# Output projection per head in token order, with the softmax reciprocal applied per token while adding

## The chip, the cores and the metric

The kernel runs on one core of one Trainium2 chip. The metric is the device time of one execution in microseconds (us): the median over several runs.

## The reference, cut to what matters

One transformer layer over 1024 tokens of width 256: causal attention with 16 heads of 128, then a mixture of 16 experts (2 per token) and a shared expert, each followed by a layer norm. What is computed in the attention:

```python
q, k, v = x @ w_aq, x @ w_ak, x @ w_av      # per head; q and k are rotated (rope)
s = q @ k.T / 128 ; s = s - 1e30 * (i < j)
p = softmax(s)
o = p @ v
r = sum over heads of o @ w_ao
x = layernorm(x + r)                        # then the experts
```

All matmuls in float32 accuracy: each operand is held as a high part and a low part (the rest), and one product is three matmuls (`three`, lines 79 to 83).

## The kernel before

All engines walk the same list of steps (`attend_walk`, line 116): 16 heads f of 8 steps i, one step per query tile of 128 tokens; heads 1 to 12 are a loop of 3 rounds with 4 heads in its body. Each engine has its own order of work inside a step, written out by hand, and semaphores between them; an engine runs its instructions in program order.

In step i of a head TensorE computes the scores of query tile i (`scores`, line 623), then one "chunk" of projection work (`chunk_at`, line 140), then transposes the probabilities of the tile two steps back ("turns", line 650). In step 6 and in step 2 of the next head it multiplies the turned probabilities with V ("values", line 702), for the first and the second 512 tokens of the head. The chunks are: in even steps Q or K of the next head, 512 tokens each (6 matmuls of 512 columns); in the odd steps of odd heads a quarter of V for the next pair of heads (12 matmuls of 256 columns); in the odd steps of even heads a quarter of the output projection of the last pair of heads (6 matmuls of 512 columns, w_o stationary, the result transposed: model columns by tokens). A chunk goes to a PSUM bank that is free in that step (`chunk_bank`, line 226): upper halves of the two score banks S in steps 0, 1 and 3, O in step 5, C otherwise.

VectorE, in a step: the row maximum of the scores (line 527), in steps 3 and 7 the low part of the attention output (`low_out`, line 511), the reading of the chunk (line 480), the low parts of the turned probabilities (line 540), now and then high parts of weights, in steps 1 and 5 the reciprocals of the softmax sums (line 518). ScalarE: the copies of chunks and turns out of PSUM, the exponentials. GpSimd: rotations and the low parts of weights. SP: all loads, and the swaps of the rotation.

The values come out transposed (head dimension by tokens), so the reciprocal of a token belongs to a column. TensorE spreads it over the partitions by four transposes of a broadcast column (line 695), ScalarE copies that out (line 434), and VectorE multiplies the values by it into o_buf (line 564); then ScalarE and VectorE make the high and low parts OT for the projection. The projected sum r_acc is (model columns by tokens). At the start of the experts' part it is transposed back by TensorE (`turn_back`, line 1291), added to x, which SP has loaded again (line 308), and normalised (lines 1119 to 1142).

Of the kernel before, what the change touches and what calls it, by code (L numbers as in the profile page):

```python
# [36 lines left out]
P = 128  # L37
# [48 lines left out]
def event_no(f, k):  # L86

    if isinstance(f, int) and f <= 0:
        return max(0, k + 1 - LATE) if f == 0 else 0
    return NEVENT * f + k + 1 - LATE  # L90


def turn_no(f, j):

    if isinstance(f, int) and f <= 0:
        return max(0, j - 3) if f == 0 else 0
    return NTURN * f + j - 3
# [42 lines left out]
def chunk_at(f, p, fs, i):  # L140

    at = f if isinstance(f, int) else 1
    if at >= H - 1 or at == 0 and i % 2:
        return None
    kind = (["q0", "o00", "k0", "o10", "q1", "o01", "k1", "o11"] if fs % 2 == 0 else
            ["q0", "v0", "k0", "v1", "q1", "v2", "k1", "v3"])[i]
    number = 9 + i // 2 if at == 0 and isinstance(f, int) else 8 * f + 5 + i
    return kind, number, (4 * f + 1 + i // 2 if i % 2 else rotation_no(f, i)), 4 * p + 5 + i // 2  # L150


def attention(nc, ctx, x, wq, wk, wv, wo, cos_t, sin_t, rows_in, x_place, r_acc):
# [6 lines left out]
    xT = [sb("xT_hi", [P, MC, T], F32R), sb("xT_lo", [P, MC, T], F32R)]  # L160
    cos, sin = x_place[:, 0:T], x_place[:, T:2 * T]
# [5 lines left out]
    raw_o = sb("raw_o", [P, 2, M])  # L167
    w_qk = [[sb(f"w_qk{n}{s}", [P, 2, MC, D], F32R) for s in range(2)] for n in range(2)]
    w_v = [sb(f"w_v{n}", [P, MC, 2, D], F32R) for n in range(2)]
    w_o = [sb(f"w_o{n}", [P, 2, M], F32R) for n in range(2)]  # L170
# [9 lines left out]
    spread = sb("spread", [P, W])  # L180
    o_buf = sb("o_buf", [P, W])
    OT = [[sb(f"OT{n}{s}", [P, T], F32R) for s in range(2)] for n in range(2)]
# [5 lines left out]
    x_tok = probs[:, 0:2].rearrange("p s (t m) -> p (s t) m", m=M)  # L188
# [11 lines left out]
    rows_zeroed, x_back = sem("rows_zeroed"), sem("x_back")  # L200
# [3 lines left out]
    chunk_full = sem("chunk_full")  # L204
# [9 lines left out]
    other_read = sem("other_read")  # L214
    cos_done = sem("cos_done")
    recip_ready = sem("recip_ready")
    o_scaled = sem("o_scaled")
# [26 lines left out]
    def _(sp):  # L244
        for h in range(2):
            sp.dma_start(x_tok[:, h * GT:(h + 1) * GT], x[0, h * W:(h + 1) * W, :].rearrange(
                "(t p) m -> p t m", p=P)).then_inc(x_in[h], 16)
# [15 lines left out]
        def load_o(pair):  # L263
            sp.dma_start(raw_o[:], wo[bass.ds(2 * pair, 2)].rearrange("n d m -> d n m")).then_inc(o_in, 16)
# [18 lines left out]
        def step(f, p, fs, i):  # L283
# [11 lines left out]
            if i == 7 and fs % 2 == 1:  # L295
                if at // 2 + 2 < H // 2:
                    sp.wait_ge(v_split, p + 2)
                    load_v(p + 2)
                if at // 2 + 1 < H // 2:
                    sp.wait_ge(o_split, p + 1)  # L300
                    load_o(p + 1)
# [3 lines left out]

        sp.wait_ge(rope_sum, 4 * H)
        x_tiles = x_place[:].rearrange("p (t m) -> p t m", t=NT)[:, :, 0:M]
        for b in range(NT // 2):
            sp.dma_start(x_tiles[:, 2 * b:2 * b + 2], x[0, 2 * b * P:(2 * b + 2) * P, :].rearrange(
                "(t p) m -> p t m", p=P)).then_inc(x_back, 16)  # L310
# [5 lines left out]
        sp.wait_ge(x_back, 16 * NT // 2)  # L316

    @block.gpsimd
    def _(pool):
# [14 lines left out]
        nc.gpsimd.memset(r_acc[:], 0.0).then_inc(zeroed, 1)  # L334

# [11 lines left out]
        def low_o(pair):  # L347
            low(raw_o[:], w_o[0][:], w_o[1][:], o_w_hi, pair + 1, o_split)
# [18 lines left out]
        def step(f, p, fs, i):  # L367
            at = f if isinstance(f, int) else 1
            ch, before = chunk_at(f, p, fs, i), rotated_at(f, fs, i)
            if before:  # L370
                low_rotated(*before)
            if ch and i % 2 == 0:
                rotate(ch[0], ch[2], 2 * f + 3 + i // 4)
            if i == 1 and fs % 2 == 0 and at // 2 + 1 < H // 2:
                low_v(p + 1)
            if i == 1 and fs % 2 == 1:
                low_o(p)
            if i == 5 and at + 2 < H:
                low_qk(f + 2, fs % 2)
# [10 lines left out]
    def _(act):  # L390
# [6 lines left out]
        def read_chunk(kind, bank, pair_slot, number, nth):  # L397
            act.wait_ge(chunk_full, number)
            if kind[0] == "v":
                t = 2 * int(kind[1])  # L400
                nc.scalar.activation(V[0][pair_slot][:, t:t + 2].rearrange("p a b -> p (a b)"), bank,
                                     ACT.Copy).then_inc(values_hi, 1)
                return

            slot = "qk".index(kind[0])
            if not isinstance(nth, int) or nth > 2:
                act.wait_ge(rope_sum, nth - 2)
            nc.scalar.activation(flat[slot][:], bank, ACT.Copy, scale=1.0 / D if kind[0] == "q" else 1.0  # L408
                                 ).then_inc(flat_ready, 1)

# [6 lines left out]
        def high_out(f, fs, g):  # L417
            act.wait_ge(o_scaled, 2 * f + g + 1)
            nc.scalar.activation(OT[0][fs % 2][:, g * W:(g + 1) * W], o_buf[:], ACT.Copy).then_inc(o_hi, 1)

        def step(f, p, fs, i):
            at = f if isinstance(f, int) else 1
            ch, before = chunk_at(f, p, fs, i), rotated_at(f, fs, i)
            if i == 3 and at > 0:
                high_out(f - 1, fs - 1, 1)
            if i == 7:
                high_out(f, fs, 0)
            if ch and ch[0][0] != "o":
                read_chunk(ch[0], chunk_bank(i), (fs // 2 + 1) % 2, ch[1], ch[2])
            g = valued_at(at, i)  # L430
            if g is not None:
                act.wait_ge(turn_full, event_no(f, SPREAD[i]))
                need(act, o_scaled, 2 * f + (0 if g == 0 else -1))
                nc.scalar.activation(spread[:], turn_ps[SPREAD[i] % 2][:], ACT.Copy).then_inc(turn_hi, 1)
            if turned_at(at, i):
                for k, _, part in TURNS[i]:
                    act.wait_ge(turn_full, event_no(f, k))
# [16 lines left out]
        for n, kind in enumerate(first_kinds[:4]):  # L454
            if n >= 2:
                high_rotated(first_kinds[n - 2], 0, n - 1)
            read_chunk(kind, first_banks[n], 0, n + 1, n + 1)
        for n in range(4, 8):
            read_chunk(first_kinds[n], first_banks[n], 0, n + 1, n + 1)
            if n in (5, 6):  # L460
                high_rotated(first_kinds[n - 3], 0, n - 2)
        attend_walk(act, step)
        high_out(H - 1, H - 1, 1)

    @block.vector
    def _(dve):
# [13 lines left out]
        def read_chunk(kind, bank, pair_slot, number, nth, v_no):  # L480
            if kind[0] in "qk":
                slot, half = "qk".index(kind[0]), int(kind[1])
                dve.wait_ge(flat_ready, nth)
                need(dve, roped, nth - 2)
                nc.vector.tensor_tensor(rotated[slot][:], flat[slot][:], cos[:, half * W:(half + 1) * W],  # L485
                                        ALU.mult).then_inc(cos_done, 1)
            elif kind[0] == "v":
                t = 2 * int(kind[1])
                dve.wait_ge(values_hi, v_no)
                nc.vector.tensor_tensor(V[1][pair_slot][:, t:t + 2].rearrange("p a b -> p (a b)"), bank,  # L490
                                        V[0][pair_slot][:, t:t + 2].rearrange("p a b -> p (a b)").bitcast(F32),
                                        ALU.subtract).then_inc(other_read, 1)
            else:
                c, w = int(kind[1]), int(kind[2])
                dve.wait_ge(chunk_full, number)
                nc.vector.tensor_tensor(r_acc[:, c, w * W:(w + 1) * W], bank,
                                        r_acc[:, c, w * W:(w + 1) * W], ALU.add).then_inc(other_read, 1)
# [9 lines left out]
        def high_o(pair):  # L507
            dve.wait_ge(o_in, 16 * (pair + 1))
            nc.vector.tensor_copy(w_o[0][:], raw_o[:]).then_inc(o_w_hi, 1)

        def low_out(f, fs, g):
# [3 lines left out]
            nc.vector.tensor_tensor(OT[1][fs % 2][:, cols], o_buf[:], OT[0][fs % 2][:, cols].bitcast(F32),  # L515
# [7 lines left out]
        def step(f, p, fs, i):  # L523
# [5 lines left out]
            if i == 3 and at > 0:  # L529
                low_out(f - 1, fs - 1, 1)  # L530
            if i == 7:
                low_out(f, fs, 0)
            ch = chunk_at(f, p, fs, i)
            if ch:
# [932 lines left out]
```

## Time and profile before

| | |
|---|---|
| median of 3 runs | 678.16 us (676.68 to 682.51) |
| span of the profiled execution | 670.2 us, 12001 instructions |
| own time of the profiled execution | not shown apart from the runs; the median is 8.0 us above the span |
| TensorE busy (matmuls) | 577.3 us, 86% |
| weight loads busy | 490.4 us, 73% |
| VectorE | 457.1 us, 68% |
| ScalarE | 375.8 us, 56% |
| GpSimd | 374.8 us, 56% |

The span counts from the first to the last instruction. Attention takes the first 520 us of it, routing and the shared expert some 65 us, the experts' tiles the rest. In the timelines below PE is TensorE, DVE VectorE, ACT ScalarE, POOL GpSimd; a row has its start in us from the span's start, its duration, engine, line, operation, output <- inputs, the shape, and in brackets the idle time of the engine before it with what ended it. L81 to L83 are the three matmuls of `three`. The duration of a matmul is modelled up to its end; the spacing of the starts is what the engine really needs.

### The profile page before, as it was taken

Reading aid. Unit: us, or ns where it says so; the run is one execution under the profiler, and the core shown is the slowest. Engines: PE = TensorE matmul, PEld = TensorE weight load, DVE = VectorE, ACT = ScalarE, POOL = GpSimd, SP = SyncE. Lnnn points to the kernel's source line nnn. Section 1 sums busy time; section 2 is a strip of 40 time slices with the busy share of each in tenths; the row PEclk is TensorE's granted clock in tenths of the full one; section 3 lists DMA queues with packets and bytes.
Section 4 is the critical chain, followed back from the end, with each engine's and each line's share of the span. In section 5 each row is a group of like instructions: output and inputs, shape, how many; then the busy total and the mean of one; then the engine's idle time right before and its main releaser. Section 6 shows DMA issues by size and latency. Waiting matters only on the chain. (4 is left out here: it accounts for less than half of the span.)

```text
span 670.2 us, 12001 instructions
## 1 busy us (share of the span) xinstructions
PE 577.3 (86%) x3483; PEld 490.4 (73%) x3484; DVE 457.1 (68%) x855; ACT 375.8 (56%) x868; POOL 374.8 (56%) x305
## 2 busy tenths in 40 slices
PE   6699999999899999989999999999897256679930
PEld 5578888888788888878888888888676235568830
DVE  3776868677576868766867778786654867735546
ACT  3375757556466657455755656574652344446644
POOL 3487667665556766656666566565500445725552
PEclk9899999999899999999999999999999776879975
DMA  7331322142123213221313221122310525555543
GB/s 219 79 79 48 92 53 48 48 110 49 39 55 85 48 47 88 56 51 48 79 48 79 53 75 48 48 56 55 86 4 0 144 73 150 187 117 155 160 132 113
DMA packets 62892, 53.68 MB, mean 80 GB/s; under 512 B 13952, under 2 KB 52880, under 8 KB 62832
## 3 DMA queue, kind: packets, MB, share of 16 engines
q1 hardware_dynamic: 60576, 46.74, 27.3%
q0 software_dynamic: 2256, 6.17, 2.6%
q8 instruction: 34, 0.56, 0.4%
q14 instruction: 26, 0.21, 0.1%
HBM read 24.81 MB, written 11.30 MB: 54 GB/s over the span
## 5 line engine op out<-in xcount | busy, mean ns | idle before, releaser
L540 DVE TENSOR_TENSOR PT_diag<-turn,PT_diag 128x128 fp32r<-128x128 f32 (+3 forms) x128 | 61.7, 482 | 68.3 <-ACT PT_diag L439 68.2
L439 ACT ACTIVATE PT_diag<-turn 128x128 fp32r<-128x128 f32 (+3 forms) x128 | 55.9, 437 | 92.7 <-PE turn L656 92.7
L339 POOL TENSOR_TENSOR QT<-rotated,QT 128x512 fp32r<-128x512 f32 x32 | 41.9, 1308 | 106.0 <-ACT QT L414 106.0
L527 DVE TENSOR_REDUCE neg_max<-S 128x1 f32<-128x128 f32 (+7 forms) x128 | 95.1, 743 | 7.6 <-PE S L639 7.5
L448 ACT ACTIVATE probs<-S,neg_max 128x128 f32<-128x128 f32 (+7 forms) x128 | 95.4, 746 | 2.9 <-DVE neg_max L527 2.7
L485 DVE TENSOR_TENSOR rotated<-flat,x_place 128x512 f32<-128x512 f32 x64 | 62.8, 981 | 48.9 <-ACT flat L408 48.9
L354 POOL TENSOR_TENSOR swapped<-swapped,x_place 128x512 f32<-128x512 f32 x60 | 90.9, 1516 | 7.7 <-DMA swapped<-flat 7.7
L656 PE MATMUL turn<-ident_a,probs 128*128 128x128 f32 x576 | 87.7, 275 | 5.6 <-DVE PT_full L540 2.9
L635 PE MATMUL S<-KT,QT 128*128 128x512 f32 (+1 forms) x192 | 75.8, 395 | 11.4 <-ACT probs L448 10.9
L358 POOL TENSOR_TENSOR rotated<-rotated,swapped 128x512 f32<-128x512 f32 x60 | 78.1, 1302 | 8.6
L656 PEld LDWEIGHTS turn<-ident_a,probs 128*128 128x128 f32 x576 | 68.8, 141 | 14.3 <-issue 3.1
L339 POOL TENSOR_TENSOR KT<-rotated,KT 128x512 fp32r<-128x512 f32 x32 | 44.0, 1374 | 53.8 <-ACT KT L414 53.8
L636 PE MATMUL S<-KT,QT 128*128 128x512 f32 (+1 forms) x192 | 64.4, 348 | 0.0
L408 ACT ACTIVATE flat<-C 128x512 f32<-128x512 f32 x46 | 27.5, 598 | 55.3 <-PE C L83 55.3
L638 PE MATMUL S<-KT,QT 128*128 128x512 f32 (+1 forms) x192 | 56.4, 348 | 0.0
L635 PEld LDWEIGHTS S<-KT,QT 128*128 128x128 f32 x192 | 37.3, 194 | 16.0 <-ACT probs L448 5.7
L966 POOL DMA_INDIRECT rows_out<-out_rows,targets x31 | 29.7, 959 | 31.3 <-ACT out_rows L1058 31.0
L540 DVE TENSOR_TENSOR PT_full<-turn,PT_full 128x512 fp32r<-128x512 f32 x64 | 43.5, 680 | 5.1 <-ACT PT_full L439 5.1
L439 ACT ACTIVATE PT_full<-turn 128x512 fp32r<-128x512 f32 x64 | 38.3, 598 | 14.9 <-PE turn L656 14.8
L81 PE MATMUL C<-xT_hi,w_qk 128*128 128x512 f32 x92 | 40.6, 441 | 1.6 <-DVE xT_lo L476 1.6
L83 PE MATMUL O<-PT_diag,V 128*128 128x512 f32 (+3 forms) x128 | 41.3, 323 | 0.0
L82 PE MATMUL O<-PT_diag,V 128*128 128x512 f32 (+3 forms) x128 | 41.2, 322 | 0.0
(273 smaller groups left out, 1670.8 us busy)
## 6 DMA issues: line engine op xcount, KB each, us to landing
swapped<-flat SPq DMA_DIRECT2D x128, 128.0 KB, 2.3
x_rows<-rows_in SPq DMA_DIRECT2D x31, 128.0 KB, 2.1
rows_in<-zero_row SPq DMA_DIRECT2D x15, 256.0 KB, 2.9
raw_qk<-L_attn_w_aq SPq DMA_DIRECT2D x16, 128.0 KB, 2.2
raw_qk<-L_attn_w_ak SPq DMA_DIRECT2D x16, 128.0 KB, 2.4
raw_v<-L_attn_w_av SPq DMA_DIRECT2D x16, 128.0 KB, 2.4
raw_o<-L_attn_w_ao SPq DMA_DIRECT2D x8, 256.0 KB, 2.9
raw<-L_ffn_Wu SPq DMA_DIRECT2D x16, 128.0 KB, 2.4
```

Source lines behind the costliest of these rows:

```text
L339: nc.gpsimd.tensor_tensor(lo, raw, hi.bitcast(F32), ALU.subtract).then_inc(ready, 1)
L354: nc.gpsimd.tensor_tensor(swapped[slot][:], swapped[slot][:], sin[:, half * W:(half + 1) * W], ALU.mult).then_inc(sin_done, 1)
L358: nc.gpsimd.tensor_tensor(rotated[slot][:], rotated[slot][:], swapped[slot][:], ALU.add).then_inc(rope_sum, 1)
L439: nc.scalar.activation(out, turn_ps[k % 2][:, 0:n * P].rearrange("p (a b) -> p a b", a=n), ACT.Copy).then_inc(turn_hi, 1)
L448: nc.scalar.activation(probs[:, i % 4, 0:w], S_ps[i % 2][:, 0:w], ACT.Exp, bias=neg_max[:, i:i + 1], accum_out=row_sum[:, i:i + 1]).then_i ...
L485: nc.vector.tensor_tensor(rotated[slot][:], flat[slot][:], cos[:, half * W:(half + 1) * W], ALU.mult).then_inc(cos_done, 1)
L527: nc.vector.tensor_reduce(neg_max[:, i:i + 1], S_ps[i % 2][:, 0:(i + 1) * P], AX.X, ALU.max, negate=True).then_inc(max_ready, 1)
L540: nc.vector.tensor_tensor(turned_place(1, (i - 2) % NT, part)[0], turn_ps[k % 2][:, 0:n * P].rearrange("p (a b) -> p a b", a=n), hi.bitcas ...
L635: pe.matmul(S_ps[i % 2][:, a:b], q[0], KT[0][s][:, a:b], start=True, stop=False)
L636: pe.matmul(S_ps[i % 2][:, a:b], q[0], KT[1][s][:, a:b], start=False, stop=False)
L638: pe.matmul(S_ps[i % 2][:, a:b], q[1], KT[0][s][:, a:b], start=False, stop=b < w)
L656: ins = pe.transpose(turn_ps[k % 2][:, a * P:(a + 1) * P], probs[:, tile % 4, kt * P:(kt + 1) * P], ident[:])
```

## The change

The output projection runs per head, with the attention output OT (a tile of 128 query tokens) stationary and w_o (256 columns) moving, so the result is tokens by model columns. There are four such output chunks per head (`o_at`: steps 1, 3, 5 and 7 of the next head), each two token tiles of three matmuls. A token's reciprocal is now one number per partition: `add_out` does r_acc = chunk x reciprocal + r_acc in one VectorE operation per token tile, last in VectorE's step. r_acc begins as x: the two loads of x at the start go into it. The spreading transposes, their copy, the multiply into o_buf, the memset of r_acc, the second load of x and the transposes and adds at the start of the experts' part go. OT is one buffer instead of two, made from the values in PSUM. w_o is loaded and split per head. V chunks move to steps 3 and 5 of every head (`v_at`; head 0 included, not heads 14 and 15). The banks: Q/K chunks in the upper half of S0 in steps 0 and 2, in C in steps 4 and 6; V in C and O; output chunks in the upper half of S1 in steps 1 and 3, in C in steps 5 and 7. In its step TensorE now takes scores, Q/K chunk, output chunk, V chunk, turns and values in that order.

```diff
-TURNS = {0: [(0, 0, 0), (1, 1, 1)], 1: [(2, 2, 0), (3, 3, 1)], 2: [(5, 4, 0)], 3: [(6, 5, 0)],
-         4: [(7, 6, 0)], 5: [(8, 7, 0)], 6: [(10, 8, 0), (11, 9, 1)], 7: [(12, 10, 0), (13, 11, 1)]}
-SPREAD = {2: 4, 6: 9}
-TURN_OF = {k: j for turns in TURNS.values() for k, j, _ in turns}
-NEVENT, NTURN = 14, 12
-LATE = 5
+TURNS = {0: [(0, 0), (1, 1)], 1: [(2, 0), (3, 1)], 2: [(4, 0)], 3: [(5, 0)],
+         4: [(6, 0)], 5: [(7, 0)], 6: [(8, 0), (9, 1)], 7: [(10, 0), (11, 1)]}
+NTURN = 12
...
+def qk_at(f, i):
     at = f if isinstance(f, int) else 1
-    if at >= H - 1 or at == 0 and i % 2:
+    if at >= H - 1 or i % 2:
         return None
-    kind = (["q0", "o00", "k0", "o10", "q1", "o01", "k1", "o11"] if fs % 2 == 0 else
-            ["q0", "v0", "k0", "v1", "q1", "v2", "k1", "v3"])[i]
-    number = 9 + i // 2 if at == 0 and isinstance(f, int) else 8 * f + 5 + i
-    return kind, number, (4 * f + 1 + i // 2 if i % 2 else rotation_no(f, i)), 4 * p + 5 + i // 2
-def attention(nc, ctx, x, wq, wk, wv, wo, cos_t, sin_t, rows_in, x_place, r_acc):
+    return ["q0", "k0", "q1", "k1"][i // 2], rotation_no(f, i), 2 * f + 3 + i // 4
+def v_at(f, fs, i):
+    at = f if isinstance(f, int) else 1
+    if at >= H - 2 or i not in (3, 5):
+        return None
+    return 2 * (fs % 2) + i // 4, 2 * f + 5 + i // 4
+def o_at(f, i):
+    at = f if isinstance(f, int) else 1
+    if at == 0 or at >= H or i % 2 == 0:
+        return None
+    return i // 2, 4 * f - 3 + i // 2
...
-    OT = [[sb(f"OT{n}{s}", [P, T], F32R) for s in range(2)] for n in range(2)]
+    OT = [sb(f"OT{n}", [P, T], F32R) for n in range(2)]
...
-    def chunk_bank(i):
-        return {0: S_ps[0][:, W:T], 1: S_ps[1][:, W:T], 3: S_ps[1][:, W:T], 5: O_ps[:]}.get(i, C_ps[:])
+    def qk_bank(i):
+        return S_ps[0][:, W:T] if i < GT else C_ps[:]
+    def v_bank(i):
+        return C_ps[:] if i == 3 else O_ps[:]
+    def o_bank(i):
+        return S_ps[1][:, W:T] if i < GT else C_ps[:]
...
-        def high_out(f, fs, g):
-            act.wait_ge(o_scaled, 2 * f + g + 1)
-            nc.scalar.activation(OT[0][fs % 2][:, g * W:(g + 1) * W], o_buf[:], ACT.Copy).then_inc(o_hi, 1)
+        def high_out(f, g):
+            act.wait_ge(values_full, 2 * f + g + 1)
+            nc.scalar.activation(OT[0][:, g * W:(g + 1) * W], O_ps[:], ACT.Copy).then_inc(o_hi, 1)
...
+        def add_out(c, bank, number):
+            dve.wait_ge(o_full, number)
+            for a in range(2):
+                t = 2 * c + a
+                ins = nc.vector.scalar_tensor_tensor(r_acc[:, t], bank[:, a * M:(a + 1) * M], recip[:, t:t + 1],
+                                                     r_acc[:, t], ALU.mult, ALU.add)
+            ins.then_inc(o_added, 1)
...
+            qk, v, o = qk_at(f, i), v_at(f, fs, i), o_at(f, i)
+            if qk:
+                read_qk(*qk)
+            if v:
+                low_values(v[0], v_bank(i), (fs // 2 + 1) % 2, v[1])
...
-            g = valued_at(at, i)
-            if g is not None:
-                n = 2 * f + 1 - g
-                dve.wait_ge(values_full, n)
-                dve.wait_ge(turn_hi, event_no(f, SPREAD[i]))
-                need(dve, o_parted, n - 1)
-                nc.vector.tensor_tensor(o_buf[:], O_ps[:], spread[:], ALU.mult).then_inc(o_scaled, 1)
+            if o:
+                dve.wait_ge(recip_ready, 2 * f - 1 + o[0] // 2)
+                add_out(o[0], o_bank(i), o[1])
...
+        def project_out(c, bank, slot):
+            for a in range(2):
+                t = 2 * c + a
+                ins = three(pe, bank[:, a * M:(a + 1) * M], [OT[b][:, t * P:(t + 1) * P] for b in range(2)],
+                            [w_o[b][slot][:] for b in range(2)], True, True)
+            ins.then_inc(o_full, 1)
...
+            qk, v, o = qk_at(f, i), v_at(f, fs, i), o_at(f, i)
+            if qk:
+                if i in (2, 6):
+                    pe.wait_ge(flat_ready, rotation_no(f, i - 2))
+                if i == 4 and at < H - 2:
+                    pe.wait_ge(values_lo, 2 * f + 5)
+                if i == 4 and at == H - 2:
+                    pe.wait_ge(o_added, 4 * f - 4)
+                if i == 6:
+                    need(pe, o_added, 4 * f - 1)
+                pe.wait_ge(qk_split, f + 2)
+                project(qk[0], qk_bank(i), (fs + 1) % 2)
+            if o:
                 if i == 3:
-                    pe.wait_ge(other_read, 4 * f + 1)
+                    pe.wait_ge(o_added, 4 * f - 3)
+                if i in (5, 7) and at < H - 1:
+                    pe.wait_ge(flat_ready, rotation_no(f, i - 1))
+                if i == 5 and at == H - 1:
+                    pe.wait_ge(o_added, 4 * f - 4)
+                if i == 7 and at == H - 1:
+                    pe.wait_ge(o_added, 4 * f - 1)
+                pe.wait_ge(o_split, f)
+                pe.wait_ge(o_parted, 2 * f - 1 + i // 4)
+                project_out(o[0], o_bank(i), (fs - 1) % 2)
...
+            if v:
+                if i == 3:
+                    need(pe, o_added, 4 * f - 4)
                 if i == 5:
-                    pe.wait_ge(o_scaled, 2 * f)
-                if i in (4, 6, 7):
-                    pe.wait_ge(flat_ready, rotation_no(f, {4: 2, 6: 4, 7: 6}[i]))
-                if kind[0] in "qk":
-                    pe.wait_ge(qk_split, f + 2)
-                elif kind[0] == "v":
-                    pe.wait_ge(v_split, p + 2)
-                else:
-                    pe.wait_ge(o_split, p)
-                    pe.wait_ge(o_parted, 2 * f - 1 + int(kind[2]))
-                chunk(kind, chunk_bank(i), (fs + 1) % 2, (fs // 2 + 1) % 2)
+                    need(pe, o_parted, 2 * f)
+                pe.wait_ge(v_split, p + 2)
+                values_of(v[0], v_bank(i))
...
-                k, n = SPREAD[i], 2 * f + 1 - g
-                turn_bank_free(f, k)
-                pe.wait_ge(recip_ready, n)
-                for a in range(GT):
-                    col = recip[:, g * GT + a:g * GT + a + 1]
-                    ins = pe.transpose(turn_ps[k % 2][:, a * P:(a + 1) * P], col.to_broadcast([P, P]), ident[:])
-                ins.then_inc(turn_full, 1)
...
-            for b in range(2 * h, 2 * h + 2):
-                dve.wait_ge(r_turned, b + 1)
-                both = slice(2 * b, 2 * b + 2)
-                ordered(nc.vector.tensor_tensor(x1[:, both, 0:M], banks[b][:].rearrange("p (t m) -> p t m", m=M),
-                                                x1[:, both, 0:M], ALU.add))
-                for t in range(2 * b, 2 * b + 2):
-                    ins = nc.vector.bn_stats(stats[:, t], x1[:, t, 0:M])
-                ordered(ins)
+            for t in range(h * GT, (h + 1) * GT):
+                ins = nc.vector.bn_stats(stats[:, t], y[:, t])
+            ordered(ins)
...
-        turn_back(r_acc, r_turned, False)
```

## Rows read from the trace of the kernel before

**Rows 1.** busy us (xcount) of PE, PEld, DVE, ACT, POOL in two stretches; clock; DMA

```profile
300.00:400.00 100.00, 100.00 (x620) 85.99 (x618) 72.03 (x120) 60.41 (x140) 64.59 (x46) 1.00 0.27 67
...
480.00:500.00 20.00, 17.63 (x110) 14.58 (x109) 11.14 (x22) 10.88 (x27) 3.38 (x3) 1.00 0.32 54
```

**Rows 2.** timeline of TensorE, first scores of two heads: start us, us, instruction

```profile
326.76 0.30 PE L635 MATMUL S<-KT,QT 128*128 128x128 f32 x1
...
356.73 0.30 PE L635 MATMUL S<-KT,QT 128*128 128x128 f32 x1
```

**Rows 3.** timeline of TensorE, chunks: a V chunk, a K chunk, an output chunk

```profile
315.70 0.36 PE L81 MATMUL O<-w_v,xT_hi 128*128 128x256 f32 x1
...
317.20 0.60 PE L656 MATMUL turn<-ident_a,probs 128*128 128x128 f32 x4
...
318.92 0.47 PE L81 MATMUL C<-xT_hi,w_qk 128*128 128x512 f32 x1
...
466.85 0.48 PE L81 MATMUL O<-OT,w_o 128*128 128x512 f32 x1
...
468.32 0.60 PE L656 MATMUL turn<-ident_a,probs 128*128 128x128 f32 x4
```

**Rows 4.** timeline of TensorE, the reciprocal's transposes and the turns behind them

```profile
320.39 0.60 PE L695 MATMUL turn<-ident_a,recip 128*128 128x128 f32 x4
...
320.82 0.60 PE L656 MATMUL turn<-ident_a,probs 128*128 128x128 f32 x4
```

**Rows 5.** timeline of VectorE, step 5 of a head

```profile
318.03 0.69 DVE L490 TENSOR_TENSOR V<-O,V 128x512 fp32r<-128x512 f32 x1 [0.44 <-ACT V L401]
...
318.64 0.68 DVE L540 TENSOR_TENSOR PT_diag<-turn,PT_diag 128x512 fp32r<-128x512 f32 x1
...
319.24 0.17 DVE L520 RECIPROCAL recip<-row_sum 128x4 f32<-128x4 f32 x1
...
319.32 1.06 DVE L527 TENSOR_REDUCE neg_max<-S 128x1 f32<-128x896 f32 x1
```

**Rows 6.** VectorE groups by shape (busy us, mean ns); line 1273 (ns min/median/max)

```profile
L540 DVE TENSOR_TENSOR PT_diag<-turn,PT_diag 128x256 fp32r<-128x256 f32 x28 | 11.4, 407 | 0.0
...
L515 DVE TENSOR_TENSOR OT<-o_buf,OT 128x512 fp32r<-128x512 f32 x28 | 34.2, 1220 | 1.5
...
L1273 DVE SCALAR_TENSOR_TENSOR r_acc<-xa,share,r_acc x8: 468/476/999, 651.1 to 662.8; 128x256 f32<-128x256 f32 x8
```

**Rows 7.** timeline of steps 0 and 1: TensorE's chunk, VectorE's low parts

```profile
329.82 0.48 PE L81 MATMUL S<-OT,w_o 128*128 128x512 f32 x1
...
330.26 0.68 DVE L540 TENSOR_TENSOR PT_full<-turn,PT_full 128x512 fp32r<-128x512 f32 x1
...
330.86 0.55 DVE L540 TENSOR_TENSOR PT_diag<-turn,PT_diag 128x384 fp32r<-128x384 f32 x1
```

**Rows 8.** timeline of TensorE, from step 3's turn to step 4's chunk

```profile
311.57 0.38 PE L656 MATMUL turn<-ident_a,probs 128*128 128x128 f32 x2
...
312.81 0.47 PE L81 MATMUL C<-xT_hi,w_qk 128*128 128x512 f32 x1
```

**Rows 9.** timeline of VectorE and TensorE, end of attention

```profile
508.08 0.17 DVE L520 RECIPROCAL recip<-row_sum 128x4 f32<-128x4 f32 x1
...
508.39 0.62 PE L695 MATMUL turn<-ident_a,recip 128*128 128x128 f32 x4 [1.75 <-DVE recip L520]
...
519.16 0.69 DVE L496 TENSOR_TENSOR r_acc<-S,r_acc 128x512 f32<-128x512 f32 x1 [0.67 <-PE S L83]
```

**Rows 10.** timeline of TensorE and VectorE, start of the experts' part

```profile
523.79 0.29 PE L1314 MATMUL Y<-ident_f,rw 16*128 16x16 f32 x2 [0.67 <-DMA bias<-L_ffn_router_bias]
...
525.37 0.18 DVE L1134 CAST rwT<-Y 128x32 fp32r<-128x32 f32 x1
...
526.76 4.17 DVE L1141 TENSOR_SCALAR x_place<-x_place,mean_var,small 128x256 f32<-128x256 f32 x4
...
539.52 1.38 DVE L1141 TENSOR_SCALAR x_place<-x_place,mean_var,small 128x256 f32<-128x256 f32 x4
```

More of the change, by code:

```diff
@@ L345, in low_v, with low_o @@
             low(raw_v[:], w_v[0][:], w_v[1][:], v_hi, pair + 1, v_split)
-        def low_o(pair):
-            low(raw_o[:], w_o[0][:], w_o[1][:], o_w_hi, pair + 1, o_split)
+        def low_o(h, slot):
+            low(raw_o[:], w_o[0][slot][:], w_o[1][slot][:], o_w_hi, h + 1, o_split)
         def rotate(kind, number, use):
@@ L456, in _ @@
                 high_rotated(first_kinds[n - 2], 0, n - 1)
[L457 to L461, printed above, removed]
+            read_qk(kind, first_banks[n], n + 1, n // 2 + 1)
+        for n in range(4):
+            high_values(n, first_banks[4 + n], 0, n + 1)
+            if n in (1, 2):
+                high_rotated(first_kinds[n + 1], 0, n + 2)
         attend_walk(act, step)
-        high_out(H - 1, H - 1, 1)
+        high_out(H - 1, 1)
     @block.vector
@@ L582, in _ @@
                 high_qk(1, 0, 1)
-        read_chunk(first_kinds[7], first_banks[7], 0, 8, 8, 4)
-        dve.wait_ge(zeroed, 4)
+        low_values(3, first_banks[7], 0, 4)
         attend_walk(dve, step)
-        low_out(H - 1, H - 1, 1)
-        for n in range(4):
-            read_chunk(["o00", "o10", "o01", "o11"][n], first_banks[n], 0, 8 * (H - 1) + 5 + n, 0, 0)
+        low_out(H - 1, 1)
+        dve.wait_ge(recip_ready, 2 * H)
+        for c in range(4):
+            add_out(c, first_banks[c], 4 * (H - 1) + 1 + c)
     @block.tensor
@@ new lines, in project, with values_of @@
+                ins = three(pe, bank, [w_qk[a][slot][:, n, c] for a in range(2)],
+                            [xT[a][:, c, w * W:(w + 1) * W] for a in range(2)], c == 0, c == 1)
+            ins.then_inc(qk_full, 1)
+        def values_of(v, bank):
+            for a in range(2):
+                t = 2 * v + a
+                for c in range(2):
+                    ins = three(pe, bank[:, a * M:(a + 1) * M],
+                                [xT[b][:, c, t * P:(t + 1) * P] for b in range(2)],
+                                [w_v[b][:, c].rearrange("p a b -> p (a b)") for b in range(2)],
+                                c == 0, c == 1)
+            ins.then_inc(v_full, 1)
@@ L642, in turn_bank_free @@
         def turn_bank_free(f, k):
[L644 to L648 removed]
+            f, k = (f, k - 2) if k >= 2 else (f - 1, k - 2 + NTURN)
+            need(pe, turn_lo, turn_no(f, k))
         def turn(f, fs, tile, k, part):
@@ L731, in _ @@
         pe.wait_ge(probs_ready, NT * H)
-        for n in range(4):
-            kind = ["o00", "o10", "o01", "o11"][n]
-            pe.wait_ge(o_split, H // 2)
-            pe.wait_ge(o_parted, 2 * H - 1 + int(kind[2]))
-            pe.wait_ge(other_read, 4 * (H - 1))
-            chunk(kind, first_banks[n], 0, 0)
+        pe.wait_ge(o_split, H)
+        pe.wait_ge(o_added, 4 * (H - 1))
+        for c in range(4):
+            pe.wait_ge(o_parted, 2 * H - 1 + c // 2)
+            project_out(c, first_banks[c], (H - 1) % 2)
 def tile_walk(eng, step, start=7):
```

251 lines of the change are left out of this document (100 added, 151 removed).

## The prediction

> **What bounds the kernel now.** I read the busy time by stretches first, then the timeline of TensorE's matmuls, then the other engines' timelines around each place that the change touches. In the middle of attention TensorE is busy for all of 100 us at full clock, VectorE for 72, ScalarE 60, GpSimd 65 [rows 1]. A busy TensorE could hide waits, so the starts decide: one head lasts 356.73 − 326.76 = 29.97 us [rows 2], and inside it matmul follows matmul. TensorE paces each middle head. Near the end of attention it is not full: 17.63 of 20 us [rows 1]. So in heads 1 to 13 each us of TensorE work or wait counts 13 times, in the ends once.
>
> **TensorE's work per head.** A V chunk is 12 matmuls of 128x256 and takes 317.20 − 315.70 = 1.50 us; an old output chunk is 6 of 128x512 (it serves half a head) and takes 468.32 − 466.85 = 1.47 [rows 3]. A new output chunk is 6 of 128x256, half a V chunk, 0.75, and 0.77 with the group's slower first matmul. Four per head make 3.08; the old ones were four per two heads, 2.94 a head. So +0.14. The reciprocal's transposes go, twice a head, 0.43 each (320.82 − 320.39) [rows 4]: −0.86. Net **−0.72 us a head**, if nothing waits.
>
> The Trainium skill (TensorE: Matmul & The Clock Gate, section Back-to-back issue gap) says that in a stream of weight loads and matmuls both set the spacing, 81 ns at 128 columns and 131 at 512. Read linearly (98 at 256, an estimate from that page), 24 new matmuls for 12 old ones would cost 0.78 us more a head instead of 0.14; the rows here, 1.50 for twelve against 1.47 for six, do not bear that out.
>
> **New waits.** The projection now shares bank C with Q/K chunks in consecutive steps, and its reader, `add_out`, stands last in VectorE's step. V chunks come in every head instead of four in every second one. I lay the new order over the old timeline.
>
> *Step 6.* The K chunk into C waits for `add_out` of the output chunk of step 5. In step 5 VectorE first takes the V low part (318.03), the turned low part (318.64) and the reciprocal (319.24), and is free at 319.32, where neg_max started [rows 5]. All hang on the V chunk, which ends as before relative to what follows. The add is two scalar_tensor_tensor of 256 columns; before has none from PSUM. Nearest rows: a plain 256-column subtract from PSUM, 0.407, and the same operation from SBUF, 0.476 [rows 6]; consecutive operations overlap by 0.08 (318.03 + 0.69 against 318.64), so two take 0.73 to 0.87. I take 0.81, nearer to the same operation, and 0.14 for the release (a reciprocal of 0.17 from 508.08, its transposes at 508.39) [rows 9]. The K chunk can start at 319.32 + 0.81 + 0.14 = 320.27, not at 318.92 [rows 3]: **+1.36**. Queued behind it on TensorE are the turns, the values of step 6 and all that follows; nothing there has slack.
>
> *Step 4.* The Q chunk into C waits for the V low part of step 3, as V sat in another bank before. In step 5 that part ends (318.03 + 0.69) 1.52 us after the turn that follows the V chunk (317.20) [rows 3, 5]; with 0.14 that is 1.66. In step 4 the chunk starts 312.81 − 311.57 = 1.24 after its turn [rows 8]: **+0.42**.
>
> *Step 1.* Between the turns of steps 0 and 1 stood a chunk of 1.47; now 0.77, from 329.82 to 330.59 [rows 7]. The turns of step 1 need the banks that VectorE frees at 330.26 + 0.68 = 330.94 and 330.86 + 0.55 = 331.41 [rows 7]; with 0.14, 331.08 and 331.55. Wait 0.49 for the first, about none to 0.1 for the second: **+0.50**.
>
> So a middle head costs −0.72 + 1.36 + 0.42 + 0.50 = +1.56, and 13 of them **+20.3 us**. Bounds for one head: the adds at 0.73 and step 1's wait gone, +1.0; all three waits half as long again, +2.7. Times 13 these are 13 and 35; over the ends' own bounds it is unlikely that all lie on one side, so I keep +9 to +30.
>
> **VectorE and the others.** Per head VectorE loses two multiplies and two 512-column adds of 0.69 [rows 9], and its two OT low parts read PSUM instead of o_buf (1.22 to about 0.68) [rows 6]: −3.8. It gains eight adds of 0.41 to 0.48: +3.3 to +3.8. Its sum stays; only its order hurts. ScalarE loses the spread copies, GpSimd the memset, SP the reload of x; all are off the path. w_o comes as 128 KB a head instead of 256 KB per pair, issued one step 7 ahead, behind the Q/K load on SP: hidden by two to three steps, about 8 us, against some 3 us.
>
> **The ends.** Head 0 gets two V chunks: 3.0 − 0.43 + 0.42 = **+3.0**. Head 14 loses four old output chunks and gets the new: −5.88 + 3.08 − 0.86, plus waits of steps 1 and 6 (0.5 and about 1.1 without V): **−2.1**. Head 15 gets 3.08 − 0.86 = 2.2, which fill the 2.4 us that TensorE idles in 480 to 500 [rows 1]: **0** (bounds −1 and +2). Around the last values: the wait for the reciprocal before them goes (0.3, from 508.08 to 508.39). Behind them stood four chunks of 1.47 and one add of 0.69, 6.6 us; now ScalarE's copy and VectorE's low part (0.7 each, 512 columns), then four adds of 0.81 that VectorE paces, with two releases 4.9 us [rows 3, 9]: **−2.0**.
>
> **Start of the experts' part.** The sum y is already in token order, so transposes and four adds of 0.69 go. The first half's rwT copy (525.37) then waits only for the router's transposes at 523.79, behind a load [rows 10]: −1.2. The four normalisations at 526.76 took 4.17 us, those at 539.52 1.38 [rows 10]; starting 1.2 us sooner they come ahead of GpSimd's subtractions: −2.8. The second half loses its adds: −1.4. Sum **−5.4**; bounds −2.8 (the adds alone) and −8.
>
> The Trainium skill (SBUF — State Buffer, section Who interferes with whom) says that a VectorE operation in a two-port mode and a GpSimd operation exclude each other, whoever starts first. The 4.17 against 1.38 agrees. By that rule the 2.8 hangs on who is first, and without it the sum would be 694.8.
>
> **Sum.** 20.3 + 3.0 − 2.1 + 0 − 2.0 − 5.4 = +13.8. The profiled execution has a span of 670.2, and the median 678.16 is 8.0 above it, taken as unchanged: 678.2 + 13.8 = **692.0 us**. With the heads at +9 and at +30: 681 to 702; the ends' bounds mostly cancel.
>
> **Rivals.**
> *Only the shared bank waits.* If VectorE reaches the lows of steps 0 and 3 earlier than in the old timeline, the waits of steps 1 and 4 vanish, and with adds of 0.73 a head costs −0.72 + 1.28: 13 × 0.56 + 3.0 − 2.1 − 2.0 − 5.4 = +0.8, **679 us**. For it: VectorE has 28 us of slack in 100. Against: both waits hang on ScalarE's and VectorE's latency behind one chunk, not on load.
> *No wait at all (faster).* If step 5's add is done before 318.92, it must begin before 318.03, ahead of the V low part; then TensorE gains 13 × 0.72 = 9.4, and with +2.6, −3.7, −2.0, −5.4 for the ends the time is **660 us**. Against: VectorE runs in program order and the add is last in it.
> *Weight loads become the bound.* Loads were busy 85.99 us in 618, 0.139 each [rows 1]; a head issues 24 new ones for 12 + 8. At 4 × 0.139 = 0.56 more a head beside the waits: 13 × 0.56 + 13.8 = +21, **699 us**. The page on issue gaps would speak for it; the V chunk's rows, against.
>
> **Chances.** The forecast 0.60, only the shared bank 0.18, no wait 0.18, weight loads 0.04. A measurement of this kernel can tell about 1%, 671.4 to 684.9. Of the forecast's case 0.05 lies below 684.9, of the middle rival 0.02 below 671.4: faster 0.18 + 0.02 = 0.20, same 0.18 − 0.02 + 0.05 = 0.21, slower 0.60 − 0.05 + 0.04 = 0.59. The range for 8 in 10 reaches into the faster case: 667 to 702; the forecast's own is 681 to 702.
>
> **What would show it.** In the new profile: heads of about 31.5 us; TensorE's idle before the C chunk (w_qk) released by VectorE's r_acc add, some 1.4 us in each of 14 heads, and before the turns of step 1 and the Q chunk of step 4; TensorE's busy share below 100 in the middle. 256-column matmuls of the projection spaced 0.12. Between attention's last add and the normalisation of the first half no transposes. I am wrong if heads stay below 30 us (the waits are not there), if the two adds take over 0.9, or if the start of the experts' part gains nothing.

## The result and the profile after

The changed kernel takes 695.98 us (median of 4 runs, 692.84 to 697.71), the kernel before beside it 679.06 (676.68 to 682.51): a ratio of 1.030, 95% interval 1.026 to 1.035. It is slower, by 16.9 us. The forecast was 692.0, with 681 to 702 for its own case. The changed kernel was timed in this round alone; in the rounds of the experiments the kernel before had medians of 678.06 and 675.83 us, and one time of 674.28. So a difference to 695.98 below can be up to 5 us off; ratios and the lengths of heads are not.

The middle of attention first. Busy time by stretches of the kernel after: the 100 us that answer to [rows 1], then one head.

```profile
core 0: us, PE busy (x) PEld busy (x) DVE busy (x) ACT busy (x) POOL busy (x), PEclk, DMA share, GB/s
300.00:400.00 100.00, 90.05 (x558) 77.38 (x556) 62.08 (x119) 50.74 (x117) 51.58 (x43) 0.97 0.24 58
384.93:416.52 31.59, 29.89 (x190) 25.77 (x190) 21.23 (x42) 17.43 (x41) 17.23 (x15) 1.00 0.25 63
```

TensorE, full before, now idles 10 us in 100. Some 5 us of that is a turn of the loop over heads, which falls into this stretch and is shown below. VectorE is busy for 21.23 us of the head, 67 in 100 where it was 72, so it is no more loaded than it was. In the head's 31.59 us TensorE is busy for 29.89. The timeline of TensorE over that head shows where the rest lies.

```profile
383.30 0.36 PE L79 MATMUL C<-w_o,OT 128*128 128x256 f32 x1
...
383.98 0.28 PE L81 MATMUL C<-w_o,OT 128*128 128x256 f32 x1
384.10 0.82 PE L664 MATMUL turn<-ident_a,probs 128*128 128x128 f32 x6
...
384.93 0.27 PE L649 MATMUL S<-KT,QT 128*128 128x128 f32 x1
...
388.38 0.28 PE L81 MATMUL S<-w_o,OT 128*128 128x256 f32 x1
389.10 1.12 PE L664 MATMUL turn<-ident_a,probs 128*128 128x128 f32 x8 [0.44 <-DVE PT_full L545]
389.98 0.42 PE L646 MATMUL S<-KT,QT 128*128 128x384 f32 x1
...
400.99 0.23 PE L650 MATMUL S<-mask,ident_b 128*128 128x128 bf16 x1
401.36 0.50 PE L79 MATMUL C<-xT_hi,w_qk 128*128 128x512 f32 x1
...
408.19 0.23 PE L650 MATMUL S<-mask,ident_b 128*128 128x128 bf16 x1
409.53 0.50 PE L79 MATMUL C<-xT_hi,w_qk 128*128 128x512 f32 x1 [1.11 <-DVE r_acc L498]
...
416.52 0.27 PE L649 MATMUL S<-KT,QT 128*128 128x128 f32 x1
```

A new output chunk takes 384.10 - 383.30 = 0.80 us. The three waits stand where they were placed: ahead of the turns of step 1 (0.44 idle; 389.10 - 388.38 - 0.12 = 0.60 from start to start, and the turns, 389.98 - 389.10 = 0.88, take 0.09 longer than before the change), of the Q chunk of step 4 (401.36 against the mask's matmul at 400.99; elsewhere 0.04 lies between the two, so 0.33), and of the K chunk of step 6 (1.11 idle; 409.53 - 408.19 - 0.04 = 1.30 from start to start). Before, the K chunk of [rows 3] started 0.04 behind the mask's matmul. The releaser of the last is the second add of step 5, and VectorE's timeline shows why it comes so late:

```profile
407.34 0.69 DVE L489 TENSOR_TENSOR V<-O,V 128x512 fp32r<-128x512 f32 x1 [1.30 <-ACT V L411]
407.95 0.68 DVE L545 TENSOR_TENSOR PT_diag<-turn,PT_diag 128x512 fp32r<-128x512 f32 x1
408.55 0.17 DVE L523 RECIPROCAL recip<-row_sum 128x4 f32<-128x4 f32 x1
408.63 0.85 DVE L498 SCALAR_TENSOR_TENSOR r_acc<-C,recip,r_acc 128x256 f32<-128x256 f32 x2
409.39 1.08 DVE L530 TENSOR_REDUCE neg_max<-S 128x1 f32<-128x896 f32 x1
```

It is the order of [rows 5] with two adds of 0.85 us together behind it. VectorE stood idle for 1.30 us ahead of this group, while the output chunk in C was already there to be read. Over the whole kernel the view of waits has one line for it, 12 times the same length, once for each head of the loop (us in total, times, longest):

```profile
PE C L79 <- DVE r_acc L498: 13.3, 12, 1.1
```

Heads 13 and 14, behind the loop, have 1.16 and 1.01 us at the same place. There the profile names no releaser, but the add ends 0.10 us ahead of the chunk both times.

The two profiled executions differ by 695.8 - 670.2 = 25.6 us of span. The starts of the heads (here the third scores matmul of step 0) divide that:

| stretch | before | after | difference |
|---|---|---|---|
| up to head 0 | 21.84 | 24.89 | +3.1 |
| head 0 | 26.53 | 29.28 | +2.8 |
| heads 1 to 13, without what the loop's two turns add | 392.2 | 411.6 | +19.4 |
| what the loop's two turns add | 7.6 | 14.0 | +6.5 |
| head 14 | 29.98 | 28.23 | -1.8 |
| head 15 to the end | 192.1 | 187.8 | -4.3 |

Where the loop over four heads turns, the two heads around it last longer than their neighbours of 31.6 (before: 30.0); "adds" is that excess, both turns together. In the timeline of TensorE after, the first turn:

```profile
186.56 0.47 PE L646 MATMUL S<-KT,QT 128*128 128x128 f32 x1 [5.27 <-issue]
...
187.93 0.63 PE L80 MATMUL S<-xT_lo,w_qk 128*128 128x512 f32 x1
188.36 0.63 PE L81 MATMUL S<-xT_hi,w_qk 128*128 128x512 f32 x1
```

TensorE waits 5.27 us for nothing that the profile shows (the last work of VectorE, ScalarE and GpSimd ahead of it ended at 184.2), and then its matmuls of 512 columns are 0.43 apart instead of 0.23: after the idle stretch it was granted the lower of its two levels, 1.2 GHz (the granted clock from 187.5 to 190.0 is 0.50).

### The profile page after: what moved, and what is told of

Its sections match the earlier page's. It is cut to its first block and busy times, and to the rows that moved or that the text cites. A ratio compares the mean times of both kernels' runs of the same rounds, so it can differ in the third digit from the quotient of the medians.

```text
span 695.8 us, 12060 instructions
## 1 busy us (share of the span) xinstructions
PE 577.5 (83%) x3531; PEld 493.9 (71%) x3532; DVE 441.2 (63%) x923; ACT 357.6 (51%) x836; POOL 352.7 (51%) x312
## 5 line engine op out<-in xcount | busy, mean ns | idle before, releaser
L664 PE MATMUL turn<-ident_a,probs 128*128 128x128 f32 x576 | 89.7, 279 | 9.4 <-DVE PT_full L545 9.2
L356 POOL TENSOR_TENSOR swapped<-swapped,x_place 128x512 f32<-128x512 f32 x60 | 77.4, 1290 | 6.4 <-DMA swapped<-flat 6.4
L484 DVE TENSOR_TENSOR rotated<-flat,x_place 128x512 f32<-128x512 f32 x64 | 52.7, 823 | 43.1 <-ACT flat L406 42.3
L341 POOL TENSOR_TENSOR KT<-rotated,KT 128x512 fp32r<-128x512 f32 x32 | 41.1, 1286 | 61.4 <-ACT KT L417 61.4
L406 ACT ACTIVATE flat<-C 128x512 f32<-128x512 f32 x31 | 18.5, 598 | 64.3 <-PE C L81 64.3
L79 PE MATMUL C<-xT_hi,w_qk 128*128 128x512 f32 x62 | 28.1, 453 | 19.8 <-DVE r_acc L498 13.3
```

The costliest lines, as they stand in the source:

```text
L341: nc.gpsimd.tensor_tensor(lo, raw, hi.bitcast(F32), ALU.subtract).then_inc(ready, 1)
L356: nc.gpsimd.tensor_tensor(swapped[slot][:], swapped[slot][:], sin[:, half * W:(half + 1) * W], ALU.mult).then_inc(sin_done, 1)
L664: ins = pe.transpose(turn_ps[k % 2][:, a * P:(a + 1) * P], probs[:, tile % 4, kt * P:(kt + 1) * P], ident[:])
```

## The experiments

Lines named are those of the kernel after.

### The kernel before, once more

> The unchanged kernel before, profiled a second time. It asks whether what differs outside the heads' steady state (the stall of 2.6 us where the loop over heads turns, against 5.3 after the change; head 0 starting at 21.6 us against 24.9) belongs to the kernels or to single executions. If it belongs to the kernels: two loop stalls of 2.6 each, head 0 at about 21.6, span near 670. If to executions: stalls that differ between the two or from 2.6, or a start later than 23 us, and a span of 675 or more. Head period 29.97 either way.

Its span is 675.4 us and its time 677.11. Three rows of its TensorE timeline, the start of head 0 and the two turns of the loop:

```profile
26.45 0.27 PE L638 MATMUL S<-KT,QT 128*128 128x128 f32 x1
...
174.37 0.32 PE L635 MATMUL S<-KT,QT 128*128 128x128 f32 x1 [0.91 <-issue]
...
298.83 0.32 PE L635 MATMUL S<-KT,QT 128*128 128x128 f32 x1 [2.90 <-issue]
```

Its busy time around the last values of attention (columns as above, the granted clock third from the end):

```profile
510.30:526.00 15.70, 13.03 (x52) 10.65 (x52) 4.83 (x8) 1.93 (x4) 0.20 (x1) 0.81 0.00 0
```

The same stretch in the first profile of before:

```profile
508.00:520.20 12.20, 10.73 (x52) 8.86 (x52) 4.31 (x8) 1.29 (x3) 0.06 (x1) 1.00 0.00 0
```

The period of its middle heads is again 29.97 to 30.09. The start belongs to the execution: head 0 began at 26.45 here and at 21.84 in the first profile of the same kernel. So does the end of attention: TensorE's granted clock there was 0.81 and 1.00. The first profile was of an execution some 6 us quicker at these two places, which accounts for most of the 8.0 us by which its span lay below the median; here time and span are 1.7 apart. The loop's turns do differ between the kernels: TensorE idled 0.91 and 2.90 here and 2.6 and 2.7 in the first profile (the turns add 5.5 and 7.6 us), and 5.3 and 5.3 after the change. The four experiments below that leave the loop as the change has it idle 4.5 to 5.4 at each turn.

### The adds of step 5 first

```diff
+            qk, v, o = qk_at(f, i), v_at(f, fs, i), o_at(f, i)
+            if o and i in (5,):
+                dve.wait_ge(recip_ready, 2 * f - 1 + o[0] // 2)
+                add_out(o[0], o_bank(i), o[1])
             if i == 3 and at > 0:
                 low_out(f - 1, 1)
...
-            if o:
+            if o and i not in (5,):
```

> Only the place of the two adds of step 5 changes: they stand right behind neg_max in VectorE's program, ahead of the V low part, the turned low part and the reciprocal. Theory (the order holds bank C): the K chunk's wait of 1.11 us in step 6 goes in 14 heads, 14 x 1.11 to 1.30 = 15.5 to 18 us less than the changed kernel, about 679 us, head period about 30.4. Rival (the 24 matmuls of 256 columns and their weight loads are what costs): no change, 696. Rival (VectorE's added work as such): no change, 696, since the same operations run.

677.35 us (675.44 to 679.84), ratio to before 1.001 (0.997 to 1.005): 18.6 below the changed kernel. The head lasts 30.28, which is 1.31 less. VectorE's timeline of one step 5:

```profile
393.46 0.87 DVE L498 SCALAR_TENSOR_TENSOR r_acc<-C,recip,r_acc 128x256 f32<-128x256 f32 x2
394.83 0.69 DVE L489 TENSOR_TENSOR V<-O,V 128x512 fp32r<-128x512 f32 x1 [0.50 <-ACT V L411]
```

TensorE's, where step 6 begins:

```profile
395.67 0.23 PE L653 MATMUL S<-mask,ident_b 128*128 128x128 bf16 x1
395.71 0.47 PE L79 MATMUL C<-xT_hi,w_qk 128*128 128x512 f32 x1
```

The adds now fill part of the time in which VectorE waited for the V chunk, and the K chunk follows the mask without a gap. The same operations run, on the same engine, in another order: so neither the added matmuls nor VectorE's load can be what cost the 18 us. Both of those rivals fall.

### The adds of step 5 twice

```diff
...
+            if twice:
+                for a in range(2):
+                    t = 2 * c + a
+                    nc.vector.scalar_tensor_tensor(scratch[:, a], bank[:, a * M:(a + 1) * M], recip[:, t:t + 1],
+                                                   r_acc[:, t], ALU.mult, ALU.add)
...
+                add_out(o[0], o_bank(i), o[1], i == 5)
```

> The two adds of step 5 are done twice, first into a scratch tile, then into the sum; all else as in the changed kernel. Theory (the adds end the wait for bank C): two more operations of 0.43 us each in 14 heads, 14 x 0.85 = 11.9 us more than the changed kernel, about 708 us, and a wait of about 1.96 instead of 1.11 us ahead of the K chunk of step 6. Rival (TensorE's own work is what costs, VectorE has 38 us of slack in 100): no change, 696.

722.12 us (718.18 to 725.86), 26 more than the changed kernel and not 12. The wait grew as expected, 1.90 us for 1.11, in the heads. Busy time of one head in the loop's first turn and of one in its third:

```profile
121.58:153.95 32.37, 29.89 (x191) 25.76 (x190) 22.00 (x44) 17.44 (x41) 17.24 (x15) 1.00 0.24 61
400.93:434.90 33.97, 31.48 (x191) 27.01 (x190) 22.10 (x44) 17.55 (x41) 17.22 (x15) 0.95 0.24 58
```

The first is 0.78 us longer than 31.59, which is the two operations. The second is 1.60 longer still, with the same number of matmuls and a granted clock of 0.95. TensorE's timeline shows the place:

```profile
426.30 0.50 PE L79 MATMUL C<-xT_hi,w_qk 128*128 128x512 f32 x1 [1.90 <-DVE r_acc L504]
...
426.90 0.63 PE L81 MATMUL C<-xT_hi,w_qk 128*128 128x512 f32 x1
427.33 0.63 PE L79 MATMUL C<-xT_hi,w_qk 128*128 128x512 f32 x1
```

Behind the wait of 1.90 the chunk runs at 1.2 GHz (0.43 apart). So a longer wait on TensorE's path can cost more than its length. Heads 1 to 4 had the same 1.90 and kept 2.4 GHz; what made the difference between them and the later heads was not tried.

### The V chunk of step 3 out of bank C

```diff
-        return C_ps[:] if i == 3 else O_ps[:]
+        return S_ps[1][:, W:T] if i == 3 else O_ps[:]
...
-        return S_ps[1][:, W:T] if i < GT else C_ps[:]
+        return S_ps[1][:, W:T] if i == 1 else C_ps[:]
```

The waits that guard the two banks move with them, and the adds of step 3 stand first in VectorE's step.

> Step 3 swaps two banks: the V chunk goes to the upper half of S1, the output chunk to C, and its two adds stand first in VectorE's step 3, so that the Q chunk of step 4 waits for adds that end while the V chunk still runs, and not for the V low part. Theory (step 4 waits for the V low part): 0.33 us less in 13 heads, 4.3 us less than the changed kernel, about 692 us, head period 31.59 - 0.33 = 31.26. Rival (what is saved at step 4 comes back as a longer wait at step 5 or 6): period 31.59, 696. The wait of step 6 stays at 1.1 either way.

689.59 us (687.31 to 690.88), 6.4 below the changed kernel; the head lasts 31.19 to 31.25, some 0.36 less. The Q chunk follows the mask at once (397.49 behind 397.45), and the wait of step 6 is still 1.11. So step 4's wait was for the V low part, which read C.

### All three waits away

The adds of step 5 stand first and the V chunk of step 3 is out of bank C, as above; besides, the second output chunk moves to step 1, and its adds behind the other two of that step:

```diff
...
+                if i == 1:
+                    add_out(1, C_ps[:], 4 * f - 2)
...
+                if i == 1:
+                    need(pe, o_added, 4 * f - 4)
+                    project_out(1, C_ps[:], (fs - 1) % 2)
...
```

> Three waits of a head are taken away at once: the adds of step 5 stand first; the V chunk of step 3 is in the upper half of S1; and the second output chunk moves from step 3 to step 1 into C, where it fills the time in which TensorE waited for a turn bank (0.44 us idle, some 0.6 from start to start). Theory: 677.4 of the kernel with the adds first, less 0.33 (step 4) and 0.5 (step 1) in 13 heads, 10.8 us: about 667, head period 30.28 - 0.83 = 29.45, which is below the 29.97 of the kernel before. Rival (VectorE's four adds together in step 1 hold up neg_max of step 2, or the next wait takes the place): 677, period 30.2 or more.

663.96 us (662.67 to 666.84), ratio to before 0.983 (0.977 to 0.989). Busy time of one head:

```profile
362.52:391.72 29.20, 29.20 (x191) 25.61 (x190) 21.56 (x42) 17.45 (x41) 17.33 (x15) 1.00 0.28 70
```

TensorE is busy for all of it. This is the change's work on TensorE without its waits: 29.20 against the 29.97 of [rows 2], 0.77 us less a head. From 30.28 - 0.36 = 29.92 the last step brought 0.72, more than the 0.5 expected. The rival, that four adds together would hold up step 2, falls.

### The loop over heads written out

```diff
-    with eng.Fori(0, 3) as it:
-        for s in range(NT, 5 * NT):
-            step(4 * it + s // NT, 2 * it + s // NT // 2, s // NT, s % NT)
-    for s in range(13 * NT, H * NT):
+    for s in range(NT, H * NT):
         step(s // NT, s // NT // 2, s // NT, s % NT)
```

> The changed kernel with heads 1 to 12 written out instead of three turns of a loop over four heads. Theory (TensorE waits for instructions where the loop turns, 5.3 us twice, and then runs at the lower clock for some 1.25 us more of time, twice): 13 us less, 683 us, no idle time of 5 us before head 5 and head 9. Rival (the instructions come late anyway, loop or not): 696 and stalls elsewhere.

683.27 us (679.76 to 685.53), ratio 1.013 (1.006 to 1.020); heads 2 to 13 now last 31.6 to 31.7, and neither stall is left.

> The kernel before with heads 1 to 12 written out. Theory (its loop stalls are shorter: 2.6 and 2.7 us, in another execution 0.9 and 2.9, with the lower clock behind them 5.4 to 7.8 in all): 5 to 8 us less, 670 to 673 us. Then the two kernels without the loop stand 10 to 13 us apart, against 17 with it: the loop's turn is 4 to 7 us of the change's cost. Rival (the loop's turn has no part in the change): both fall by the same, and stay 17 apart.

674.13 us (669.94 to 679.19), ratio 0.998 (0.993 to 1.002): hardly less, where 5 to 8 were expected. The stalls went there too, but written out every second head lasts 31.05 instead of 30.0, with one wait more in TensorE's timeline:

```profile
119.98 0.29 PE L692 MATMUL turn<-ident_a,recip 128*128 128x128 f32 x1 [0.79 <-DVE recip L517]
```

The same 31.03, with the same wait of 0.79, stands in the loop version for head 13, the one behind the loop. So this run doesn't measure the loop's share of the change alone; the 9 us between the two kernels without a loop have this wait of the kernel before in them.

> Both: the three waits taken away and the heads written out. Theory: 667 - 13 = 654 us, about 3.5% below the kernel before. Rival (once the loop is gone the instructions come late elsewhere): 660 or more.

647.81 us (646.90 to 648.57), ratio to before 0.959 (0.953 to 0.965): the change without its three waits and without the loop is the quickest of all that ran here.

### Where the loop's instructions lie

24, 60 or 96 matmuls of 128 columns, read by nobody, ahead of the first projections:

```diff
+        for _ in range(24):
+            pe.matmul(turn_ps[1][:, 0:P], ident_b[:], mask[:], start=True, stop=True)
         for n, kind in enumerate(first_kinds):
```

> The changed kernel with 24 matmuls of 128 columns more (into a free bank, read by nobody) ahead of the first projections, so that all of TensorE's later instructions stand 24 matmuls and 24 weight loads further on; the loop over heads is otherwise the same. Theory (the stall where the loop turns depends on where the loop's instructions lie, and the change moved them): stalls other than 5.3 us with one of the three paddings, 24, 60 and 96, near 2.6 or below. Rival (the stall comes with the loop's body, or with what runs around its turn): 4.5 to 5.4 us at both turns with every padding. Time: about 1 us more than the changed kernel for the padding itself.

> As the last, with 60 matmuls. Theory of the place: in one of the three paddings the two stalls fall to about 2.6 us or less, 5 to 8 us of time. Rival: 4.5 to 5.4 us at both turns. The padding itself costs 3 us.

> As the last, with 96 matmuls. Theory of the place: in one of the three paddings the two stalls fall to about 2.6 us or less. Rival: 4.5 to 5.4 us at both turns. The padding itself costs 5 us.

One run each: 689.73, 688.91 and 691.44 us, 4.5 to 7 below the changed kernel although each does more; the kernel before had 674.28 beside them, so these times alone prove little. The heads do: the loop's two turns add 6.3, 7.5 and 5.9 us instead of 14.0. TensorE's timeline with 96 matmuls, at the first turn:

```profile
189.09 0.32 PE L646 MATMUL S<-KT,QT 128*128 128x128 f32 x1 [1.82 <-ACT probs L448]
```

With 24 matmuls TensorE's wait behind the first turn is this:

```profile
190.23 1.12 PE L664 MATMUL turn<-ident_a,probs 128*128 128x128 f32 x8 [2.88 <-DVE PT_full L545]
```

And ScalarE's timeline of that kernel, 1.4 us sooner:

```profile
188.85 0.60 ACT L439 ACTIVATE PT_full<-turn 128x512 fp32r<-128x512 f32 x1 [1.61 <-issue]
```

The theory of the place holds: the heads are the same instructions, and their position moved. That they also start later is not the reason: with 60 matmuls head 0 begins at 25.15, and at 24.89 in the changed kernel. With 24, TensorE passes the turn without a stall and waits one step later; VectorE, the releaser named, itself waits for ScalarE, and ScalarE's row ends in "issue", so there it is ScalarE that stands still for nothing the profile shows. About 6 us for both turns is left in each placement, and the kernel before had as much. Which position is good, why, and what the engines wait for at a turn stay open.

## Why the prediction was right, and where not

| step | forecast | measured |
|---|---|---|
| TensorE's work per head | -0.72 | -0.77 (no_waits against before) |
| step 6, K chunk behind the adds | +1.36 | +1.31 (adds first) |
| step 4, Q chunk behind the V low part | +0.42 | +0.36 (V not in C) |
| step 1, turns behind their banks | +0.50 | +0.72 (chunk moved there); 0.69 read off the timeline |
| one head | +1.56 | +1.62 and +1.50 in turn (29.97 and 30.09 before) |
| heads 1 to 13 | +20.3 | +19.4, the loop's turns apart |
| head 0 | +3.0 | +2.8 |
| head 14 | -2.1 | -1.8 |
| the loop's turns | no term | +6.5; +8.5 against the second profile of before |
| head 15 and around the last values | -2.0 | -0.1, or -2.0 at an equal clock |
| start of the experts' part | -5.4 | -3.9 (-4.3 against the second profile) |

**The waits** were right in place and releaser, and near in size. The price of two adds, bounded by 0.73 and 0.87 from [rows 6], was 0.85, near the upper end; the 0.81 taken was a little low. The release of the chunk took 0.05 (408.63 + 0.85 to 409.53), not 0.14, and the two misses nearly cancelled. Step 1 was short by 0.2. In the working for step 6, 320.27 - 318.92 is 1.35 and not 1.36, 0.1 us over the heads.

**The rivals.** Only the shared bank's wait (679 us) and no wait at all (660 us) are out by the three gaps in the timeline. "Weight loads become the bound" is out by the head without waits: 29.20 with all 24 new matmuls in it. The Trainium skill (TensorE: Matmul & The Clock Gate, section Back-to-back issue gap) would have made those 24 cost more, by the estimate in the prediction. A new chunk measured 0.80 where half a V chunk is 0.75 [rows 3], so the rows decided rightly.

**Heads 1 to 13** were counted at the same +1.56 each; head 13 had 31.03 before, not 29.97 (the wait for the reciprocal seen above), so it grew by 0.6 only.

**The loop's turn** is the step that the sum lacked. Each turn was there to be seen before (heads 4 and 8 last some 32.8 us), and the prediction has no term for it; it grew from 7.6 to 14.0 us for both. The paddings show that it hangs on the position of the instructions and not on the projection.

**The span against the median.** The forecast span was 670.2 + 13.8 = 684.0, and the profile's is 695.8. Of the 11.8 between them 6.5 are the loop's turns, 1.5 the start of the experts' part, and some 5 the start and the end of attention, at which the first profile was quick; the heads gave 0.9 back. The forecast added 8.0 us for the median without saying what they were. The second profile shows it: 1.7 lie outside the span, and most of the rest is that quick start and end. So the 8.0 covered those 5 us, which was partly luck, and 4.0 us of miss were left. The spans' own difference, 25.6, overstates the change by about those 5 us.

**The ends.** From the start of the last values to the last add it took 519.85 - 508.77 = 11.1 us before and 549.64 - 538.63 = 11.0 after, at granted clocks of 1.00 and 0.84. In the second profile of before, at 0.84 in this stretch, it took 525.12 - 512.11 = 13.0: at a like clock the forecast -2.0 is there. Behind the last values, where TensorE's matmuls have the same spacing in all three profiles, both of before need 6.4 us to the last add, and after needs 4.7. The experts' start gave -3.9 from the last add to the end of the second normalisation (21.05 to 17.14). VectorE's timeline after:

```profile
547.21 2.43 DVE L498 SCALAR_TENSOR_TENSOR r_acc<-S,recip,r_acc 128x256 f32<-128x256 f32 x6
...
555.13 2.87 DVE L1147 TENSOR_SCALAR x_place<-r_acc,mean_var,small 128x256 f32<-128x256 f32 x4
...
565.40 1.38 DVE L1147 TENSOR_SCALAR x_place<-r_acc,mean_var,small 128x256 f32<-128x256 f32 x4
```

GpSimd's timeline beside the first four normalisations, before and after:

```profile
526.51 3.61 POOL L951 TENSOR_TENSOR w_all<-raw,w_all 128x768 fp32r<-128x768 f32 x2 [3.44 <-ACT w_all L977]
...
555.87 3.80 POOL L962 TENSOR_TENSOR w_all<-raw,w_all 128x768 fp32r<-128x768 f32 x2 [3.00 <-ACT w_all L988]
```

The failed term is the -2.8 for the first four normalisations: they took 2.87 for 4.17 [rows 10], not 1.38. They did start ahead of GpSimd's subtractions, but only by 0.74 us. Three of them came first and took 0.41 each; the fourth met the subtraction and took 1.90. The rows of before could have told it: the normalisations began 0.25 behind the subtraction (526.76 and 526.51), so starting 1.2 sooner puts them at most 0.95 ahead, and four take 1.38. The Trainium skill (SBUF — State Buffer, section Who interferes with whom) lets whoever issues first keep the shared ports for that one instruction. The three at 0.41 and the one at 1.90 agree with that.

## What to carry to other kernels

When a new producer is put into a shared buffer, read off where the instruction that frees the buffer stands in its engine's program, and what that engine waits for ahead of it: here two adds behind a wait for another chunk cost 18 us, and with the same two adds in front of it TensorE does not wait for them at all. Take away one wait at a time and then all: the period without any (29.20) tells whether the change saves work, apart from whether its order wastes it. The Trainium skill (Perfetto Trace Analysis, section Matmuls) advises that independent matmul groups rotate through different PSUM banks, so that reading one bank overlaps the next group's matmuls. The runs agree: all three waits went by moving work or by another bank, with no operation saved.

## What was not expected of the hardware

**A loop's turn costs microseconds on the engine that paces.** TensorE idled 5.27 and 5.33 us at the two turns, released by nothing shown, and the two turns added 14.0 us with the lower clock behind them; moved by 24 to 96 matmuls, the same loop lost 5.9 to 7.5, and written out it lost nothing. The Trainium skill (Advanced Engine Details and Errata, section Control Flow Timing) gives a compare-and-branch about 108 ns. The idle time at a turn was some 50 times that here, and 0.9 to 2.9 us in the kernel before.

**A wait can cost the clock as well.** With 1.90 us of idle time ahead of the K chunk, heads 1 to 4 ran at a granted 1.00 and the later ones at 0.95, 1.60 us a head; with 1.11 us no head of the middle fell.
